# Cross attention: the first half's eight probability tiles added into two instead of three, and the sums taken one step later

## The edit

The first half's eight tiles had the groups 0-2, 3-5 and 6-7; they now have 0-3 and 4-7. The second half keeps its three groups. The first half's visit moves from step 10 to step 11 of its round, the second half's from step 2 to step 3 of the next round. VectorE's inversion (one step behind the visit), GpSimd's normalisation (three steps behind) and the steps that hold three maxima or one move along. In the last round the tail's work keeps its steps. The weights of the tail are put in the order in which the probability buffers come free. Causal self attention is as before.

```diff
     groups = ([(0, 4), (4, 2), (6, 2), (8, 4)] if causal else
-              [(0, 3), (3, 3), (6, 2), (8, 3), (11, 3), (14, 2)])
+              [(0, 4), (4, 4), (8, 3), (11, 3), (14, 2)])
...
-    sum_at = {h: last_step[h] + LATE + 3 for h in range(HALVES)}
+    sum_at = {h: last_step[h] + (LATE + 3 if causal else 4) for h in range(HALVES)}
...
-    chunk_at = [PROBS_AT + h * 8 * KB for h in (1, 2, 0, 3, 4, 5, 6, 7, 8, 9)] + [k * 8 * KB for k in range(4)] + [188 * KB]
+    chunk_at = [PROBS_AT + h * 8 * KB for h in range(10)] + [k * 8 * KB for k in range(4)] + [188 * KB]
```

## The program it belongs to

```python
x = _layernorm(tgt, n1_g, n1_b)
tgt = tgt + _block_sparse_self_attn(x, ...)      # causal
x = _layernorm(tgt, n2_g, n2_b)
tgt = tgt + _mha_cross(x, memory, ...)           # every query sees all 1024 keys
x = _layernorm(tgt, n3_g, n3_b)
return tgt + relu(x @ ff_w1.T + ff_b1) @ ff_w2.T + ff_b2

def _mha_cross(...):
    scores = einsum('bhqd,bhkd->bhqk', q, k) / sqrt(Dh)
    p = softmax(scores, axis=-1)
    out = einsum('bhqk,bhkd->bhqd', p, v)
```

## Baseline

| | |
|---|---|
| median of three runs | 3136.9 us |
| the profiled execution, its own time | 3142.49 us |
| its span in the profile | 3140.4 us |
| TensorE matmul busy, of the span | 2975.6 us, 95% |
| GpSimd busy | 1899.7 us, 60% |
| VectorE busy | 1742.3 us, 55% |
| ScalarE busy | 1263.7 us, 40% |
| mean granted TensorE clock | 0.979 |

### One profiled run, no edit

The page is one execution under the profiler, slowest core; times in us unless marked ns, Lnnn a source line. Parts: engine busy times, 40 slices in busy tenths (PEclk is TensorE's granted clock), DMA queues, the critical chain, the costliest instruction groups (busy, mean ns, idle before and its releaser), DMA issues.

```text
span 3140.4 us, 39518 instructions
## 1 busy us (share of the span) xinstructions
PE 2975.6 (95%) x15266; PEld 1965.6 (63%) x15266; DVE 1742.3 (55%) x2837; ACT 1263.7 (40%) x2367; POOL 1899.7 (60%) x984
## 2 busy tenths in 40 slices
PE   9999998999999968999999999999879999999999
PEld 7888886444444437864444444444348888888887
DVE  5455657777777535757777777777642222222221
ACT  3123223555555525446666666666532111111111
POOL 4224323888888776548888888888757343333422
PEclk9899999999999989999999999999889999999999
DMA  7455764544555137742342422423031101011000
GB/s 268 154 161 177 244 203 121 111 110 109 113 115 115 45 122 249 215 131 55 76 87 55 102 62 66 98 55 92 24 112 43 40 28 41 14 40 41 27 14 14
DMA packets 199537, 310.17 MB, mean 99 GB/s; under 512 B 15011, under 2 KB 93363, under 8 KB 199347
## 3 DMA queue, kind: packets, MB, share of 16 engines
q1 hardware_dynamic: 199350, 307.64, 35.9%
HBM read 189.04 MB, written 117.44 MB: 98 GB/s over the span
## 4 chain that ended last, share of the span: by engine, by line
PE 55%; DVE 4%; DMA 2%; POOL 1%; issue 1%; ACT 1%; SPq 0%; DVEq 0%; ACTq 0%; POOLq 0%
PE m_ring L89 14%; PE m_o_ps L89 11%; PE e_st L1232 8%; PE e_pv L1244 7%; PE e_nat L1215 7%; PE c_ring L89 5%; PE e_st L1258 3%; DVE e_neg_max L1125 2%; DMA e_qs<-e_max_lo 1%; DVE m_xn L1583 0%; PE c_tr L799 0%; DMA e_vs<-cv 0%; DVE m_ow_lo L1608 0%; DVE m_xt_lo L1590 0%; POOL m_hid_lo L1558 0%
## 5 line engine op out<-in xcount | busy, mean ns | idle before, releaser
L1069 POOL TENSOR_TENSOR e_probs<-e_probs 128x2048 f32<-128x2048 f32 x159 | 727.3, 4582 | 142.7 <-ACT e_probs L1044 137.9
L1044 ACT ACTIVATE e_probs<-e_st 128x512 f32<-128x512 f32 x1024 | 558.0, 598 | 371.4 <-PE e_st L1232 353.5
L1125 DVE TENSOR_REDUCE e_neg_max<-e_nat 128x1 f32<-128x1024 f32 x512 | 603.1, 1217 | 175.2 <-PE e_nat L1215 170.1
L1044 ACT ACTIVATE b_probs<-b_st 128x512 f32<-128x512 f32 (+3 forms) x768 | 340.4, 490 | 277.4 <-PE b_st L1232 267.7
L1122 DVE CUSTOM_DVE_ANT_0 b_nat<-b_nat,mask_qk 128x128 f32<-128x128 f32 (+7 forms) x512 | 374.2, 783 | 81.1 <-PE b_nat L1215 79.7
L1232 PE MATMUL e_st<-e_qs,e_ks 98*128 98x512 f32 x1024 | 398.1, 433 | 12.5 <-DMA e_qs<-e_max_lo 9.5
L1558 POOL TENSOR_TENSOR m_hid_lo<-m_hid,m_hid_hi 128x512 fp32r<-128x512 f32 x128 | 168.3, 1315 | 383.9 <-DVE m_hid_hi L1596 383.9
L1069 POOL TENSOR_TENSOR b_probs<-b_probs 128x1536 f32<-128x1536 f32 (+3 forms) x126 | 370.9, 2943 | 38.0 <-PE b_pv L1244 35.3
L1596 DVE CAST m_hid_hi<-m_hid 128x512 fp32r<-128x512 f32 x128 | 60.0, 469 | 575.7 <-ACT m_hid L1477 575.7
L1215 PE MATMUL e_nat<-e_ks,e_qs 96*128 96x512 f32 x1024 | 327.8, 401 | 20.8 <-DVE e_neg_max L1125 13.5
L1232 PEld LDWEIGHTS e_st<-e_qs,e_ks 98*128 98x128 f32 x1024 | 177.2, 190 | 267.5 <-ACT e_probs L1044 189.3
(11 more groups left out here) (184 smaller groups left out, 5308.2 us busy)
## 6 DMA issues: line engine op xcount, KB each, us to landing
b_qs<-sq_hi SPq DMA_DIRECT2D x32, 512.0 KB, 6.7
b_ks<-sk_hi SPq DMA_DIRECT2D x32, 512.0 KB, 11.3
e_qs<-cq_hi SPq DMA_DIRECT2D x32, 512.0 KB, 6.7
e_ks<-ck_hi SPq DMA_DIRECT2D x32, 512.0 KB, 12.6
ck_hi<-p_part_hi SPq DMA_DIRECT2D x32, 256.0 KB, 3.2
ck_lo<-p_part_lo SPq DMA_DIRECT2D x32, 256.0 KB, 3.5
cv<-p_tok_out SPq DMA_DIRECT2D x32, 256.0 KB, 3.2
p_x<-in_x SPq DMA_DIRECT2D x8, 1024.0 KB, 7.4
```

The costliest lines, as they stand in the source:

```text
L1044: act.activation(probs[:, home(n, k), j, first:TOK], st_ps[:, bank_at("scores", blk), first:TOK], ACT.Exp).then_inc(exped, 1)
L1069: pool.tensor_tensor(into, into, probs[:, home(n, k), :, first:TOK], ALU.add).then_inc(added, 1)
L1125: dve.tensor_reduce(neg_max[:, u:u + 1], found, AX.XY, ALU.max, negate=True).then_inc(maxed, 1)
```

## On the chip

About level: a run takes 0.32% less time than it did.

| | before | after |
|---|---|---|
| median | 3134.7 us (10 runs, 3133.56 to 3141.04) | 3125.6 us (10 runs, 3121.14 to 3129.67) |
| ratio | | 0.9968, 95% interval 0.9959 to 0.9978 |
| profiled execution, its own time; its span | 3142.49; 3140.4 us | 3128.85; 3126.8 us |
| TensorE matmul busy | 2975.6 us | 2958.1 us |
| GpSimd busy | 1899.7 us | 1975.3 us |

The change makes the kernel 0.32% faster, 9.1 us by the medians. The two profiled executions are 13.6 us apart. Both lay above the median of their kernel, the one of before by 7.8 us, the one of after by 3.2 us, so single traces say where time goes and the medians say how much.

A forecast was written before the change was run, and what follows sets the result against it. The prediction took TensorE to bound steady cross attention through its chain of matmul groups. From 3136.9 us it took 13.8 us for the shorter visits and 1 us at the stage's end, giving 3122 us, range 3116 to 3130 us.

The forecast's parts named there:

- The saving on TensorE: First half's sum visit in cross attention: 16 passes for 24, 1.72 us for 2.58, saving 0.86 us in 16 rounds, 13.8 us.
- ScalarE and VectorE wait for the visit: Steady cross attention: the reason given why all of the 13.8 us saved on TensorE is on the path.
- The 56.7 us: Steady cross attention before the change: one (batch, head group) on TensorE's chain of waits, taken as 1856.33 - 1799.60 us.
- GpSimd keeps up with eleven adds: Cross attention round: GpSimd needs 52.9 us, 48.3 before, in a new round of 55.9 us, with 3 us to spare.
- The rival: Cross attention: sum visit waits 4.58 us for GpSimd's added add; 60 us over 16 rounds, 3196 us; slower by over 0.2%: 0.05.
- The visit is one step later than before, and this gives the room.: First half's visit at step 11: comes at about 39 us, GpSimd's sixth add ends about 33 us after the first tile's weighing.
- I count 1 us of gain here: End of the stage: VectorE's normalising for the tail, ahead of the inversion, can start some 5 us earlier; 1 us gained.

## Review

### Why the prediction was right in sign and range, and wrong about the end of the stage

**The main cause.** The kernel is faster because TensorE's sum visit of the first half does 16 passes in place of 24, and this visit stands on the chain of waits. It took 1.72 us in place of 2.58 us, and the steady round fell from 56.5 or 56.6 us to 55.7 us. With the new groups alone, and the visits where they had been, the kernel took 3118.1 us against 3135.1 us (ratio 0.9947), with the same 55.7 us a round. With the visits moved alone it took 3142.4 us and the round stayed at 56.5 us. So the groups make the whole gain, and moving the visits takes part of it back: 0.24% of the time, about 7 us.

**The saving on TensorE** was forecast as 0.86 us in each of 16 rounds, 13.8 us. Right: a steady round fell from 56.5 to 55.7 us. The reason given was only half right. The forecast said that ScalarE and VectorE wait for the visit; the waits for it in the trace after are VectorE's turning of the sums alone, 67.8 us in 30 times in cross attention, and none is ScalarE's. The visit counts because the chain of waits runs through TensorE's own instructions. The 56.7 us that the prediction gave for a round of before holds two errors that nearly cancel. Its start, 1799.60 us, is the edge of a view, and the visit began at 1799.17 us, so that round took 57.16 us; and it is one with a longer DMA wait (2.76 us, 2.18 us in most).

**GpSimd keeps up with eleven adds.** Right, with 2.2 us a round to spare, where 3 us were forecast. The rival, in which the visits wait for GpSimd, did not come true here: in the whole kernel they waited 0.7 us. But the limit is near: with the second half's tiles added into two as well, twelve adds in all, a round took 58.05 us, 2.35 us more than with the change (not a whole add), the visits waited 92.3 us for GpSimd in all, and the kernel took 3163.7 us.

**"The visit is one step later than before, and this gives the room."** Wrong. With the visit at its old step the round is just as short. The later step bought nothing.

**"I count 1 us of gain here", at the end of the stage.** This is the step that failed, together with moving the visits being put at no cost. The forecast took it that VectorE's normalising for the tail, once ahead of the inversion of the sums, starts 5 us earlier and so brings TensorE forward. In the trace after, it did start right behind the reciprocal root (`m_rstd`) that it needs, but it ran beside GpSimd's adds for 14.53 us, and TensorE's scores waited 9.26 us for the inversion behind it. TensorE's turning of its result began 2299.37 - 2279.48 = 19.9 us behind the root, against 2314.72 - 2293.42 = 21.3 us before, and this 1.4 us was lost again by the end of the stage. From the root to the last normalisation of cross attention 37.8 us went by, against 37.1 and 36.1 us in two traces of before. Putting the normalising back behind the inversion gave 36.8 us. So in place of 1 us gained, the move of the visits costs some 7 us by the medians (3142.4 us with it alone, 3135.1 us before). The forecast had no term for that. With it the sum is 3134.7 - 13.8 + 7.3 = 3128.2 us, against 3125.6 us measured. A fall of 14.8 us was forecast and one of 9.1 us came; the range of 3116 to 3130 us was wide enough to hold it.

**The groups alone gained 17.0 us, 3 us more than their passes.** Their trace has 32.6 us from the root to the last normalisation, where the kernel before, the change and its variants with the same eleven adds have 36 to 38 us. VectorE's four normalisings took 11.24 us there against 14.91 us before: the first one began 0.25 us ahead of a GpSimd add and took 0.51 us, where before it began 0.6 us into one and took 4.24 us. In that trace this is 3.7 us of luck in timing: both kernels have the same order of work there.

**What stays open.** Why moving the visits costs 7 us is not shown. With the visits moved alone, 99.3 us went by between the last turning of the maxima and the last normalisation, against 95.0 and 91.9 us before, and most of the difference lies ahead of the root. Between the groups alone and the change (90.4 and 97.5 us) most of it lies behind the root, where the four normalisings took 14.53 us again. So the two prices of 7 us are not shown to be the same thing, and single traces could not split them. In the stretch from the last turning to the reciprocal root the granted TensorE clock is at its lower level for a time that differs between executions: the change took 59.7 us for it, and a copy in which only VectorE's normalising behind that stretch was moved 56.1 us. With the second half's visit alone put back the kernel took 3123.2 us against 3140.4 us for the kernel before on the same chip. That ratio, 0.9942, is clear of the change's 0.9968 and speaks for the second half's visit as the one that costs; but the copy with the normalising moved, both visits late, has 0.9954 on that chip, between the two. VectorE's bias adds for the tail stood on the chain for 16.22 us with the visits moved alone, but took as long with the groups alone, the fastest kernel.

**VectorE beside GpSimd.** VectorE operations of 0.6 us stretch to several microseconds while GpSimd adds: four bias adds took 2.46 us in the trace of before, where GpSimd stood for most of the time, and 16.22 us beside its adds with the visits moved alone. The Trainium skill, "GPSIMD Engine Reference", section Specifications, says that GpSimd shares its SBUF interfaces with VectorE and that the two contend where a VectorE instruction has two SBUF inputs or uses a two-port mode. The trace agrees for the bias adds, which read two tensors from SBUF.

### What to carry to other kernels

Work moved from the bounding engine to a side engine paid here what the bounding engine's visit shrank by, as long as the side engine had idle time left in the round. Count that idle time first: here it was good for one add per round, and a second one turned a gain of 0.3% into a loss of 0.9%. Before a visit is moved to give an engine room, run it unmoved: here it needed no room, and with the move the gain was 9 us in place of 17. A row at the edge of a view may be cut off, so take a period from rows inside it.

### What the runs showed of the hardware

- Adds of 128 x 2048 float32 in a row on GpSimd took 4.64 us each (27.82 us for six), against a mean duration of 4.58 us for one. With 12 adds in a round this was 0.5 us.
- VectorE's normalisings (128 x 512) beside back-to-back adds on GpSimd took 4.2 to 4.8 us each where an add was running, and 0.51 us where one slipped in ahead of an add. A start that differed by less than 1 us against GpSimd's adds was worth 3.7 us for four of them.
- After a stretch in which TensorE stood from 2230 to 2235 us and the granted clock was at 0.50, two kernels with TensorE's instructions in the same order up to there got the full clock back some 10 us apart, and the pieces in which this lies took 59.7 and 56.1 us.
